# Attention tiles taken two at a time, with products between the pairs

**Profile.** The page is one execution under the profiler, slowest core; times in us unless marked ns, Lnnn a source line. Parts: engine busy times, 40 slices in busy tenths (PEclk is TensorE's granted clock), DMA queues, the critical chain, the costliest instruction groups (busy, mean ns, idle before and its releaser), DMA issues.

```text
span 127.8 us, 3878 instructions; the slowest of 8 cores (125.1 to 127.8 us)
## 1 busy us (share of the span) xinstructions
PE 108.1 (85%) x1655; PEld 96.8 (76%) x1655; DVE 73.0 (57%) x164; ACT 51.4 (40%) x92; POOL 60.5 (47%) x63
## 2 busy tenths in 40 slices
PE   0010199999999997999999999999999999999990
PEld 0010145599988986999999899999898988997990
DVE  1086999388023739173738282828276869867242
ACT  4064300299566376336563526563431312122000
POOL 7459930310002777877374645454546455670000
PEclk9999999999999999999999999999999999999999
DMA  3999999900000000000000000000000031004053
GB/s 78 226 289 299 315 315 348 346 32 0 5 0 15 0 5 0 8 0 5 0 5 0 5 0 8 0 5 0 5 0 5 0 151 39 8 1 188 35 218 132
DMA packets 3377, 9.88 MB, mean 77 GB/s; under 512 B 512, under 2 KB 1440, under 8 KB 3360
## 3 DMA queue, kind: packets, MB, share of 16 engines
q1 hardware_dynamic: 3360, 9.64, 23.2%
HBM read 7.18 MB, written 2.41 MB: 75 GB/s over the span
## 4 chain that ended last, share of the span: by engine, by line
PE 82%; DMA 8%; DVE 4%; issue 1%; ACT 1%; SPq 1%; POOL 0%
PE acc L343 31%; PE acc L338 18%; PE acc L340 14%; DMA x_all<-in_x 8%; PE o_bank L374 7%; PE acc L383 6%; PE s_bank L356 6%; DVE raw L553 2%; SPq L277 1%; DVE pT_pair L515 1%; DVE x_all L528 1%; POOL rstd L682 0%; ACT oT_hi L454 0%; ACT x_all L429 0%; ACT w_hi L467 0%
## 5 line engine op out<-in xcount | busy, mean ns | idle before, releaser
L639 POOL TENSOR_TENSOR probs<-probs,peak 128x384 f32<-128x384 f32 (+1 forms) x13 | 10.8, 832 | 32.2 <-DVE peak L498 32.2
L646 POOL TENSOR_TENSOR p_pair<-probs,inv_pair 128x768 f32<-128x768 f32 (+1 forms) x13 | 19.3, 1482 | 8.3 <-DVE inv_pair L507 5.9
L496 DVE TENSOR_TENSOR probs<-s_bank,mask 128x384 f32<-128x384 f32 (+1 forms) x13 | 7.2, 556 | 23.6 <-PE s_bank L356 23.6
L343 PE MATMUL acc<-x_hi,w_hi 128*128 128x384 f32 (+2 forms) x72 | 17.2, 346 | 1.1 <-ACT x_all L429 0.8
L343 PE MATMUL acc<-x_hi,w_lo 128*128 128x384 f32 (+2 forms) x72 | 16.9, 342 | 0.0
L343 PE MATMUL acc<-x_lo,w_hi 128*128 128x384 f32 (+2 forms) x72 | 16.8, 341 | 0.0
L438 ACT ACTIVATE k_pair<-acc,k_bias,parity 128x384 f32<-128x384 f32 (+1 forms) x24 | 14.7, 673 | 4.7 <-PE acc L343 4.7
L553 DVE BATCH_NORM_STATS2 raw<-x_all 128x6 f32<-128x384 f32 (+5 forms) x22 | 12.0, 595 | 6.5 <-DMA x_all<-in_x 6.5
L383 PE MATMUL acc<-p_pair 128*128 128x384 f32 (+1 forms) x20 | 9.5, 625 | 6.8 <-DVE raw L553 6.8
L652 POOL TENSOR_TENSOR x_all<-x_all,v_bias 128x384 f32<-128x384 f32 (+1 forms) x13 | 13.2, 1015 | 3.0 <-ACT x_all L429 3.0
L343 PEld LDWEIGHTS acc<-x_hi,w_hi 128*128 128x128 f32 x72 | 12.9, 188 | 2.3 <-ACT x_all L429 1.1
(11 more groups left out here) (63 smaller groups left out, 178.5 us busy)
## 6 DMA issues: line engine op xcount, KB each, us to landing
w_raw<-in_w SPq DMA_DIRECT2D x4, 576.0 KB, 14.3
x_all<-in_x SPq DMA_DIRECT2D x3, 576.0 KB, 7.5
out<-x_all SPq DMA_DIRECT2D x3, 576.0 KB, 2.8
x_all<-in_x SPq DMA_DIRECT2D x2, 512.0 KB, 11.5
x_all<-in_x SPq DMA_DIRECT2D x1, 624.0 KB, 10.6
out<-x_all SPq DMA_DIRECT2D x3, 208.0 KB, 2.0
x_all<-in_x SPq DMA_DIRECT2D x2, 256.0 KB, 12.4
x_all<-in_x SPq DMA_DIRECT2D x1, 240.0 KB, 12.5
```

The lines of the kernel that those rows point to most:

```text
L343: mm = pe.matmul(dst, ws[wi][:, KINDS.index(kind), k, e * P:(e + 1) * P], xs[xi][:, k, last - n:last], **flags)
L639: pool.tensor_tensor(p, p, peak[0:n, t % 2, :].unsqueeze(2).to_broadcast([n, H, T]), ALU.subtract).then_inc(shifted, 1)
L646: pool.tensor_tensor(p_pair[t % 2][0:n], probs[t % 2][0:n].unsqueeze(2).to_broadcast([n, H, PAIR, T]), inv_pair[0:n, t % 2].unsqueeze(3).t ...
```

**Starting point.**

| | before |
|---|---|
| time, median of 3 runs | 129.12 us (128.8 to 129.12) |
| profiled execution, its own time | 129.64 us |
| its span on the slowest core | 127.8 us |
| granted TensorE clock over the span | 0.999 |
| PE busy | 108.1 us (85%) |
| DVE busy | 73.0 us (57%) |
| POOL busy | 60.5 us (47%) |
| ACT busy | 51.4 us (40%) |
| PE's share of the chain that ended last | 82% |
| PE busy, 60 to 68 us and 76 to 84 us | 8.00 of 8.00 us each |

**Computes.**

```python
def _gn(v, G=32, eps=1e-05):
    B_, H_, W_, C_ = v.shape
    g = v.reshape(B_, H_, W_, G, C_ // G)
    m = jnp.mean(g, axis=(1, 2, 4), keepdims=True)
    s = jnp.var(g, axis=(1, 2, 4), keepdims=True)
    return ((g - m) / jnp.sqrt(s + eps)).reshape(v.shape)

def _L0_conv_ref(x, w_qkv, w_proj, b_proj):      # x: (4, 32, 98, 384), 12 heads of 32
    qkv = (x @ w_qkv.T).reshape(B, T, N, 3, H, hd)
    qkv = jnp.transpose(qkv, (3, 0, 4, 2, 1, 5))
    q, k, v = (qkv[0], qkv[1], qkv[2])
    attn = jnp.einsum('bhnqd,bhnkd->bhnqk', q, k) * scale
    attn = jnp.where(causal_mask, -jnp.inf, attn)
    attn = jax.nn.softmax(attn, axis=-1)
    out = jnp.einsum('bhnqk,bhnkd->bhnqd', attn, v)
    out = jnp.transpose(out, (0, 3, 2, 1, 4)).reshape(B, T, N, C)
    return out @ w_proj.T + b_proj

x = x + _L0_conv_ref(_gn(x), w_qkv, w_proj, b_proj)
```

**Patch.** Tiles go in pairs. Group g takes the scores of tiles 2g and 2g+1, attends to tiles 2g-3 and 2g-2, and then does the units of FILLS[g]; there are 8 groups where there were 15 slots. Both tiles of a pair have their own half of the score banks and of the attention banks. split_hi of an odd tile waits until the even tile after it has been attended to, and split_lo likewise for its high parts. The order of work on ScalarE, VectorE and GpSimd is rewritten to go with it. The four last groups hold 5, 4, 4 and 3 units, and the three units of the last block's y stand alone behind the attention to tiles 11 and 12.

```diff
@@ -73,14 +73,22 @@
     return [(kind, b, e) for kind in "kq" for e in range(KC)]
 
 
-SLOTS = TILES + 2
 PROLOGUE = kq(0) + [("v", LAST, 0)]
-FILLS = [kq(t // 3 + 1)[2 * (t % 3):2 * (t % 3) + 2] if t < 3 * (NB - 1) else [] for t in range(SLOTS)]
-for _t in range(LAST):
-    FILLS[_t + 1].insert(0, ("v", _t, 0))
-
-for _n, _t in enumerate((9, 9, 10, 10, 11, 12, 12, 13, 14, 14, 14, 14)):
-    FILLS[_t].append(("y", _n // KC, _n % KC))
+
+
+GROUPS = TILES // 2 + 2
+SCORES = [[t for t in (2 * g, 2 * g + 1) if t < TILES] for g in range(GROUPS)]
+ATTENDS = [[t for t in (2 * g - 3, 2 * g - 2) if 0 <= t < TILES] for g in range(GROUPS)]
+
+FILLS = [[("v", 0, 0)] + kq(1) + [("v", 1, 0)],
+         [("v", 2, 0)] + kq(2)[:4] + [("v", 3, 0)],
+         [("v", 4, 0)] + kq(2)[4:] + kq(3)[:2] + [("v", 5, 0)],
+         [("v", 6, 0)] + kq(3)[2:] + [("v", 7, 0)],
+         [("v", 8, 0)] + [("y", 0, e) for e in range(KC)] + [("v", 9, 0)],
+         [("v", 10, 0)] + [("y", 1, 0), ("y", 1, 1)] + [("v", 11, 0)],
+         [("y", 1, 2)] + [("y", 2, e) for e in range(KC)],
+         [("y", 3, e) for e in range(KC)]]
+assert len(FILLS) == GROUPS
 ORDER = PROLOGUE + sum(FILLS, [])
 Y_ORDER = [u for u in ORDER if u[0] == "y"]
 KEPT_ORDER = [u for u in ORDER if u[0] != "y"]
@@ -265,8 +273,9 @@
 
             return tensor[:, :, first:first + n].rearrange("p c (r n) -> p r c n", n=min(n, HALF))
 
-        def o_parts(n):
-            return o_bank[:, 0:max(1, n // HALF), 0:KC * HALF].rearrange("p r (c n) -> p r c n", c=KC)[:, :, :, 0:min(n, HALF)]
+        def o_parts(t):
+            n, at = TILE[t][2], t % 2 * KC * HALF
+            return o_bank[:, 0:max(1, n // HALF), at:at + KC * HALF].rearrange("p r (c n) -> p r c n", c=KC)[:, :, :, 0:min(n, HALF)]
 
         block = ctx.enter_context(nc.Block())
 
@@ -348,12 +357,13 @@
                 b, first, n = TILE[t]
 
                 pe.wait_ge(kept, kept_count(("q", b, KC - 1)))
-                wait(pe, masked, t)
+                wait(pe, masked, t // 2 * 2)
                 for c in range(KC):
                     for q in range(n // T):
                         for r in range(PAIR):
                             at = slice(HALF * r, HALF * r + HALF)
-                            mm = pe.matmul(s_bank[T * q:T * q + T, r, c * HALF:(c + 1) * HALF],
+                            to = t % 2 * KC * HALF + c * HALF
+                            mm = pe.matmul(s_bank[T * q:T * q + T, r, to:to + HALF],
                                            qT[b % 2][at, c, first + T * q:first + T * q + T],
                                            k_pair[b % 2][at, c, first // T + q, :, :].rearrange("p s k -> p (s k)"),
                                            start=True, stop=True, tile_position=(HALF * r, T * q))
@@ -365,13 +375,14 @@
                 pe.wait_ge(p_ready, t + 1)
 
                 pe.wait_ge(v_biased, (t + 1) % TILES + 1)
-                wait(pe, o_split, t)
+                wait(pe, o_split, (t - 1) // 2 * 2 + 1)
                 for c in range(KC):
                     for h in range(HC):
                         head = c * HC + h
                         for r in range(max(1, n // HALF)):
                             at, wide = slice(HALF * r, HALF * r + min(n, HALF)), min(n, HALF)
-                            mm = pe.matmul(o_bank[HD * h:HD * h + HD, r, c * HALF:c * HALF + wide],
+                            to = t % 2 * KC * HALF + c * HALF
+                            mm = pe.matmul(o_bank[HD * h:HD * h + HD, r, to:to + wide],
                                            v_of(t)[at, head * HD:(head + 1) * HD],
                                            pT_pair[t % 2][at, head, :, :].rearrange("p s t -> p (s t)")[:, 0:wide],
                                            start=True, stop=True, tile_position=(HALF * r, HD * h))
@@ -401,12 +412,12 @@
             for unit in PROLOGUE:
                 product(unit)
 
-            for t in range(SLOTS):
-                if t >= 2:
-                    attend(t - 2)
-                if t < TILES:
+            for g in range(GROUPS):
+                for t in SCORES[g]:
                     score(t)
-                for unit in FILLS[t]:
+                for t in ATTENDS[g]:
+                    attend(t)
+                for unit in FILLS[g]:
                     product(unit)
 
         @block.scalar
@@ -447,11 +458,11 @@
 
             def split_hi(t):
                 b, first, n = TILE[t]
-                act.wait_ge(attended, t + 1)
+                act.wait_ge(attended, t + 1 + t % 2)
                 if b >= OTS:
 
                     act.wait_ge(acc_done, done_count(("y", b - OTS, KC - 1)))
-                act.copy(parts_of(oT[b % OTS][0], first, n), o_parts(n)).then_inc(o_hi, 1)
+                act.copy(parts_of(oT[b % OTS][0], first, n), o_parts(t)).then_inc(o_hi, 1)
 
 
             act.wait_ge(cleared, 1)
@@ -467,18 +478,18 @@
                 act.activation(ws[0][:, n, k, at], w_raw[:, n, k, at], ACT.Copy, scale=rstd[:, :]).then_inc(w_hi, 1)
             for unit in PROLOGUE:
                 keep(unit)
-            for t in range(SLOTS):
-                if t >= 2:
-                    split_hi(t - 2)
-
-                units = [unit for unit in FILLS[t] if unit[0] != "y"]
-                for unit in units[:1]:
+            for g in range(GROUPS):
+                units = [unit for unit in FILLS[g] if unit[0] != "y"]
+                for t in ATTENDS[g]:
+                    split_hi(t)
+                for n in range(2):
+                    for t in SCORES[g][n:n + 1]:
+                        exponential(t)
+                    for unit in units[n:n + 1]:
+                        keep(unit)
+                for unit in units[2:]:
                     keep(unit)
-                if t < TILES:
-                    exponential(t)
-                for unit in units[1:]:
-                    keep(unit)
-                if t == 1:
+                if g == 1:
 
                     act.wait_ge(w_loaded["p"], 16)
                     act.copy(ws[0][:, 3, :, :], w_raw[:, 3, :, :]).then_inc(wp_hi, 1)
@@ -487,11 +498,13 @@
         def _(dve):
             def mask_and_peak(t):
                 n = TILE[t][2]
-                dve.wait_ge(scored, t + 1)
+
+                dve.wait_ge(scored, min(t // 2 * 2 + 2, TILES))
 
                 wait(dve, normed, t - 1)
                 p = probs[t % 2][0:n]
-                scores = s_bank[0:n, :, 0:KC * HALF].rearrange("p r (c m) -> p c r m", c=KC)
+                at = t % 2 * KC * HALF
+                scores = s_bank[0:n, :, at:at + KC * HALF].rearrange("p r (c m) -> p c r m", c=KC)
                 masks = mask[0:n, :, :].rearrange("p s k -> p (s k)").unsqueeze(1).unsqueeze(1).to_broadcast([n, KC, PAIR, HALF])
                 dve.tensor_tensor(p.rearrange("p (c r s) k -> p c r (s k)", c=KC, r=PAIR), scores, masks, ALU.add).then_inc(masked, 1)
                 dve.wait_ge(masked, t + 1)
@@ -517,9 +530,9 @@
 
             def split_lo(t):
                 b, first, n = TILE[t]
-                dve.wait_ge(o_hi, t + 1)
+                dve.wait_ge(o_hi, t + 1 + t % 2)
                 hi, lo = (parts_of(e, first, n) for e in oT[b % OTS])
-                dve.tensor_tensor(lo, o_parts(n), hi, ALU.subtract).then_inc(o_split, 1)
+                dve.tensor_tensor(lo, o_parts(t), hi, ALU.subtract).then_inc(o_split, 1)
 
             def add_y(unit):
                 _, g, e = unit
@@ -617,18 +630,27 @@
             dve.wait_ge(mask_ready, QUADS)
             dve.wait_ge(x_split, NB)
             dve.wait_ge(b_loaded, 16)
-            for t in range(SLOTS):
-                if t < TILES:
+            for g in range(GROUPS):
+                first, second = (SCORES[g][n:n + 1] for n in range(2))
+                adds = [unit for unit in FILLS[g] if unit[0] == "y"]
+                for t in first + second:
                     mask_and_peak(t)
-                if t >= 2:
-                    split_lo(t - 2)
-                if 0 < t <= TILES:
-                    turn_p(t - 1)
-                if t < TILES:
+                for t in ATTENDS[g]:
+                    split_lo(t)
+                for t in first:
                     sum_and_invert(t)
-                for unit in FILLS[t]:
-                    if unit[0] == "y":
-                        add_y(unit)
+                if 0 < g < GROUPS - 1:
+                    turn_p(2 * g - 1)
+                for unit in adds[:1]:
+                    add_y(unit)
+                for t in second:
+                    sum_and_invert(t)
+                for unit in adds[1:2]:
+                    add_y(unit)
+                for t in first:
+                    turn_p(t)
+                for unit in adds[2:]:
+                    add_y(unit)
 
         @block.gpsimd
         def _(pool):
@@ -686,16 +708,22 @@
             pool.tensor_copy(fills[0], means).then_inc(fill_hi, 1)
             pool.wait_ge(fill_hi, 1)
```

(20 more changed lines are left out.)

**Outcome.** Run time went down by 0.53%.

The changed kernel takes 128.58 us, median of 18 runs (127.72 to 129.0), the kernel before 129.13 us, also of 18 (128.68 to 130.22). The ratio is 0.9947, 95% interval 0.9924 to 0.997: faster, by about half a per cent.

What follows compares the result with a forecast made beforehand. TensorE was taken as the bound from the first scores to the last y product. 129.1 - 2.0 - 0.7 + 1.7 + 0.3 = 128.4 us, set to 128.2 us because attention 12 loses its own short slot; range 127.0 to 129.7 us.

Steps and rivals of the forecast that it cites:

- Fewer passages between units and array products: Between attentions: going from units to array products and back costs 0.28 us; fifteen groups become eight, saving 2.0 us.
- The wait of 0.84 us: Among the slots: TensorE's wait for an accumulator behind ScalarE's cast of the output weights should mostly go, saving 0.7 us.
- Both splits exposed ahead of the last y: After the attention to tiles 11 and 12: both splits must end before the last block's y, 1.7 us of idle TensorE.
- VectorE late in the groups of four units: Groups of four units: VectorE has nearly as much work as the group lasts, so 0.3 us is added.

**Why the prediction was right, and which of its steps were not.**

**Main cause of the outcome.** The pairs save about 3 us of TensorE's time, and the tail gives all of that back on a core whose clock falls and half of it on the others, because nothing is left to do between the attention to tiles 11 and 12 and the last block's y. That gap costs twice: 1.55 us of idle time on every core, and then, on about a third of the cores and on the slowest of all in each of 18 runs, 1.5 us more, since the clock is granted at 0.50 while the last y runs (6.92 us with it, 5.37 us without). Most of what is left of the gain comes from a wait of 0.84 us in the middle of the kernel before that the changed kernel does not have: it made the stretch from the first scores to the start of the last addition of y 1.1 us longer on the cores that had it, and the slowest core's stretch went from 87.98 to 87.09 us. With nine matmuls whose results nobody reads in the gap the time fell from 128.58 to 127.32 us. With one y unit in it, moved from the group before, it fell to 125.61 us, a ratio to before of 0.9735 (0.9685 to 0.9786).

**Fewer passages between units and array products (the small matmuls of scores and attention), 15 groups become 8, 7 x 0.28 = 2.0 us: right.** With a unit put between scores and attention in six groups, and the nine matmuls in the gap in both kernels, the stretch from the first scores to the last addition grew by 1.7 us (87.1 us, not 85.3 us), 0.29 us for each passage. It was read from one slot as what remains when the units and the array stretches are subtracted, and this remainder was a true cost although no row shows it as a wait.

**The wait of 0.84 us, put down to ScalarE's large cast and priced at 0.7 us: the wait went, its reason was wrong.** The prediction took the releaser that the row named, ScalarE keeping v behind that cast, and held that more array work behind the cast would remove it. On core 1 of the kernel before, ScalarE's instructions lie at the same distances from the attention, and TensorE does not wait. The timeline of core 5, the profiled one, and then of core 1:

```profile
46.56 0.71 PE L374 MATMUL o_bank<-pT_pair,x_all 64*32 64x64 f32 x48
...
49.60 0.48 ACT L429 COPY x_all<-acc 128x384 f32<-128x384 f32 x1 [0.59 <-PE acc L338]
```

```profile
44.91 0.71 PE L374 MATMUL o_bank<-pT_pair,x_all 64*32 64x64 f32 x48
...
47.75 0.69 PE L343 MATMUL acc<-x_hi,w_hi 128*128 128x384 f32 x3
47.95 0.48 ACT L429 COPY x_all<-acc 128x384 f32<-128x384 f32 x1 [0.59 <-PE acc L338]
```

ScalarE's copy stands 3.04 us behind the attention on both (49.60 - 46.56 and 47.95 - 44.91). On core 1 the next product starts 2.84 us behind it, before that copy, and so needs nothing from it. On core 5 it starts 3.84 us behind (50.40). By the program it waits for the unit four places back, kept long before. Four of the eight cores had the wait, a fifth 0.31 us of it, and the stretch of the four was 1.1 us longer (88.0 and not 86.9 us). With one unit of y moved earlier, far behind this place, one core of eight had it, and after the change none.

What goes with it is a packet of the instruction queue (q8 in part 3 of the page of the profile, 13 packets of 16 KB each). Core 5 has one of these packets between 46 and 49 us and no other DMA traffic there; core 1, which does not wait, had the same packet before 43 us:

```profile
core 5: us, PE busy (x), PEclk, DMA share, GB/s
46.00:49.00 3.00, 2.97 (x106) 1.00 0.03 5
```

```profile
core 1: us, PE busy (x), PEclk, DMA share, GB/s
46.00:49.00 3.00, 3.00 (x29) 1.00 0.00 0
```

On the five cores that waited this packet started 0.9 to 1.4 us behind the attention and landed 1.5 to 1.7 us ahead of the late product; on the three others it started 3.7 us ahead of the attention. With the unit of y moved earlier it is the same: 0.9 us behind the attention on the one core that waited, 3.4 to 4.0 us ahead of it on the other seven. So the wait goes with a late packet of instructions, and not with ScalarE; that TensorE waits for this packet is inferred from the times. No run changed this alone, and why the packet is late on some cores stays open. As the slowest core of before was one of the four, the absence of the wait is part of the gain, to a degree that was not measured.

**Not in the prediction: the scores of a block's first tile waited for q.** Before, the unit ahead of the array products at the start of a block was its last q, and only the attention stood between. Core 5 of the kernel before:

```profile
53.73 0.72 PE L374 MATMUL o_bank<-pT_pair,x_all 64*32 64x64 f32 x48
53.84 0.58 ACT L434 ACTIVATE x_all<-acc,bias 128x384 f32<-128x384 f32 x1 [0.98 <-PE acc L343]
54.47 0.56 PEld L356 LDWEIGHTS s_bank<-k_pair,x_all 64*32 64x32 f32 x48 [0.18 <-ACT x_all L434]
```

The scores come 0.74 us after the attention's start, where elsewhere it is 0.53 us. Three blocks did so, 0.21 + 0.21 + 0.24 = 0.66 us. Since the change a v unit stands between the last q and the scores, and ScalarE keeps q under it.

**Both splits exposed ahead of the last y, 1.7 us: right, and its second price was missed.** The gap is 1.55 us. What the prediction left out is that the clock would answer to it. This is the step that failed: "1.7 us of idle TensorE" is not all that such a gap costs, and with 1.5 us more on the slowest core the tail weighs 3.0 us.

**VectorE late in the groups of four units, 0.3 us: a wait of about this size was there, but not for VectorE.** Four of the eight cores have a wait of 0.26 to 0.54 us ahead of the attention to tile 8, and four have none there. On core 6 that attention starts at 99.43, and VectorE's transpose of tile 8 had ended at 96.42 (95.46 + 0.96), so it was not VectorE that was late. Here too a packet of the instruction queue stands near: it landed 0.36 to 0.72 us behind the start of the group's scores on the four that waited and 0.24 to 0.27 us behind it on the others.

The account on cores at full clock: 86.9 - 2.0 (passages) - 0.66 (q) - 0.27 (the transpose of tile 12 is no longer waited for) + 1.55 (gap) = 85.5 us. Measured were 85.44 and 85.49 us on the two of them with the wait ahead of tile 8, and 85.15 to 85.28 us on the three without it, so 0.2 to 0.4 us of gain has no account. With the clock's 1.5 us on top, and against a slowest core before that had the wait of 0.84 us, the time moved by 0.55 us. The 128.2 us forecast came near to 128.58 us partly by luck: a cost that was missed, 1.5 us, stood against gains that were missed as well, 0.66 us for q and 1.1 us, not 0.7, for the wait.

The Trainium skill, in "TensorE: Matmul & The Clock Gate", section "Part 1: The HAM clock gate", says that TensorE's clock has two levels, 1.2 and 2.4 GHz, and that the activity monitor behind it runs freely and not in step with the kernel. The rows agree as far as they go: the granted clock is 1.00 or 0.50 over whole windows (0.81 and 0.99 where it changes inside one), and of the eight cores of one execution with the same gap of 1.55 us three lost the clock and five kept it.

**What to carry to other kernels.**

When work is regrouped to save passages, look at the last group by itself: what stood between a producer and the consumer that ends the kernel may have gone into an earlier group, and moving a single independent unit back can be worth more than the regrouping (3.0 us here, against 2.0 us for seven passages). Price an idle gap of TensorE ahead of dense products at its length plus a chance of a lowered clock behind it (seen behind 1.55 us, not behind 0.70 or 0.84 us), and since the slowest of eight cores sets the time, a chance of a third on each core is nearly a certainty for the kernel. Before a releaser named in the trace goes into a sum, compare a core that did not wait, and look at the packets of the instruction queue.

**What the runs showed of the hardware that was not expected.**

- A gap of 1.55 us on TensorE, with 1.0 us of small array products ahead of it, was enough for the granted clock to fall to 0.50 on 50 of 144 cores. A gap of 0.70 us at the same place, and one of 0.84 us in the middle of the kernel, left it at 1.00 on every core of the profiled executions. On the slowest core it fell only when the products had begun again (1.00 in the window from 116 to 117 us, all idle, and 0.50 from 118 us), and dense products ran at half speed for over 3 us before it came back.
- Going from products on the whole array to small ones on parts of it and back costs 0.26 to 0.29 us, whether two or four stretches of small products stand between, and no row shows it as a wait.
- Four of eight cores with the same program waited 0.8 to 0.9 us at one place where three others did not wait at all. On those that waited a 16 KB packet of the instruction queue landed 1.5 to 1.7 us ahead of the wait's end; on the three others it had landed over 5 us ahead of the same product. The releaser that the row names, ScalarE, stood at the same distance on a core that did not wait. That the packet is the cause is inferred from the times, not tested by a run.
